# One block for the first stage, a search loop written out, three loads ahead of a branch, one cast moved

## The chip, the cores and the metric

The kernel runs on one core of one Trainium2 chip. The metric is device time in microseconds (us) of one execution. Five engines run their own instruction streams and meet at semaphores: PE (TensorE: PE multiplies, PEld loads the stationary side), DVE (VectorE), ACT (ScalarE), POOL (GpSimd) and SP (SyncE), which issues nearly all DMAs here.

## What is computed

Two layers, each a cross attention and a feed-forward network (FFN) with a residual around it, over x (32 batches of 100 rows, 256 wide) and a context of 1444 rows for each batch:

```python
x = x + L0_xattn(_layernorm(x), W_qkv, W_o, ..., ctx, ctx, 54)   # one head; softmax over the 54 best scores of a row
x = x + L0_ffn(_layernorm(x), gate_w, w1, b1, w2, b2)            # the 2 of 8 experts with the largest summed logits
x = x + L1_xattn(_layernorm(x), ctx, mask, wq, bq, ..., wo, bo)  # 16 heads, rows quantized to 8 bits ahead of wq and wo
x = x + L1_ffn(_layernorm(x), w_gating, w_linear)                # operands rounded to fp8, gelu gate
```

The queries of the first attention are `layernorm(x) @ W_qkv[0:256].T`, scaled by one coefficient made of four scalars (beta_q, beta_k, gate, log_tau). The mask is all zeros, which the kernel finds out at run time.

## The kernel before

The program is a sequence of blocks. In a block each engine has a list of its own; at its end all engines meet at a barrier, and none starts the next block sooner.

**First stage, four blocks** (lines 116 to 370). `prepare_weights` loads the weights, quantizes and turns them, makes the coefficient from the four scalars (ACT waits for these at the head of its list, line 207), and loads x in four quarters (L157) after the weights, the scalars and the bias rows. `norm_stats` takes the statistics of all 32 batches (bn_stats, L269), then one short chain of small operations, a square root on ACT (L289) and a reciprocal (L284). `norm_turn` scales the batches in eight groups of four (L313), PE turns each group (eight transposes, L333) and ACT copies it to XNT (L344). `memory_queries` multiplies each group by the query weight (four products that the trace counts as eight MATMUL records, L359) and ACT copies the result to QT (L369). PE does all transposes, then all products.

**Memory attention** (`memory_attention`, lines 379 to 862). For each batch the context (1408 KB + 36 KB) comes in four buffers (L375, L376), PE turns it (L523), ACT copies it to one tile `ctxT` (L651), PE makes scores (L534), ACT copies them out, and SP stores the turned context to DRAM for the heads (L454). `ctxT` is a single tile, so ACT's copy of batch b+1 waits until the store of batch b has landed:

```python
            def copy_context(b, first=False):
                if not first:
                    act.wait_ge(ct_out, 16 * b)
```

DVE searches the 54th best score of each row (`choose`): 48 MAX8 over pieces (L783), seven rounds over the 384 candidates (L754 to L761), a comparison `short`, whose sum over rows PE makes (`short_rows`, L511, which stands in PE's list behind the next batch's transposes and scores). DVE copies the sum (L793), loads it into a register and branches: a full search where a row came up short, else one semaphore increment (L796 to L799), then the masked weights (L803). Batches 0 to 3 are written out one by one; batches 4 to 31 are a loop of two batches a pass (L811).

**Experts, heads, last FFN.** `head_attention` is one block. SP reads the flag `masked` that tells whether the mask is zero, branches (L1424, L1425) and runs one of two copies of its program; the program begins with the first turned context (L1348), the first rows of queries (L1351) and the second context, which waits for the first to land. In `last_ffn` DVE scales a group (L2003) and rounds it to fp8 (L2010), POOL widens that to bf16 (`cast_rows`, L1967), PE turns it (L1887).

Of the kernel before, what the change touches and what calls it, by code (L numbers as in the profile page):

```python
# [114 lines left out]

def prepare_weights(g, t, w):
# [19 lines left out]
    gate_in, gate_turned = g.sem("gate_in"), g.sem("gate_turned")  # L136
# [3 lines left out]
    with nc.Block() as block:  # L140
        @block.sync
        def _(sp):
# [3 lines left out]
            for n in names:  # L146
                sp.dma_start(raw[n][:], rows_of(src[n])).then_inc(w_in, 16)
            for i, n in enumerate(("beta_q", "beta_k", "gate", "log_tau")):
# [10 lines left out]
            sp.dma_start(raw_gate[:], w["L0_ffn_gate_w"]).then_inc(gate_in, 16)  # L159
            sp.dma_start(raw_b1[:], w["L0_ffn_b1"].rearrange("e (f p) -> (e f) p", p=P)).then_inc(gate_in, 16)  # L160
            sp.wait_ge(rows_in, 16 * 9)
# [13 lines left out]
        def _(dve):  # L175
# [26 lines left out]
            dve.wait_ge(rows_in, 16 * 9)  # L202
# [3 lines left out]
        def _(act):  # L206
            act.wait_ge(s_in, 64)
# [16 lines left out]
            act.activation(t["gT"][:], turned["wk"][:, 0, 0:KC * E].rearrange("p (k e) -> p k e", k=KC), ACT.Copy).then_inc(own_rows, 1)  # L224
            act.activation(t["b1_all"][:], turned["wk"][:, 0, E * FC:2 * E * FC], ACT.Copy).then_inc(own_rows, 1)

        @block.tensor
        def _(pe):
# [21 lines left out]
            pe.wait_ge(gate_in, 32)  # L250
            pe.wait_ge(copied, len(names))
            for k in range(KC):
                pe.transpose(turned["wk"][:, 0, k * E:(k + 1) * E], raw_gate[:, k * P:(k + 1) * P], t["ident"][0:E, 0:E])
            pe.transpose(turned["wk"][:, 0, E * FC:2 * E * FC], raw_b1[:], t["ident"][0:E * FC, 0:E * FC]).then_inc(gate_turned, 1)


def norm_stats(g, t, tag):

    nc = g.nc
    st = g.sb(f"stats_{tag}", [S, B, 6])  # L260
    a, d, v, sd = (g.sb(f"{n}_{tag}", [S, B]) for n in ("msum", "mdiff", "var", "std"))
    chain, var_done, std_done = g.sem(f"stat_chain_{tag}"), g.sem(f"var_done_{tag}"), g.sem(f"std_done_{tag}")
    stat = g.sem(f"stat_{tag}")
    with nc.Block() as block:
        @block.vector
        def _(dve):
            with dve.Fori(0, GROUPS) as gi:
                for j in range(GROUP):
                    dve.bn_stats(st[:, gi * GROUP + j, :], t["X"][:, gi * GROUP + j, :]).then_inc(stat, 1)  # L269
            dve.wait_ge(stat, B)  # L270
            ch = Chain(dve, chain)

            dve.tensor_tensor(a[:], st[:, :, 1], st[:, :, 4], ALU.add).then_inc(chain, 1)
            dve.tensor_tensor(d[:], st[:, :, 1], st[:, :, 4], ALU.subtract).then_inc(chain, 1)
            dve.tensor_tensor(v[:], st[:, :, 2], st[:, :, 5], ALU.add).then_inc(chain, 1)
            ch.n = 3
            dve.wait_ge(chain, 3)
# [12 lines left out]


def norm_turn(g, t, tag, out, f8=False):

    nc = g.nc
    dt, ident = (BF16, t["identb"]) if f8 else (F32, t["ident"])
    if f8:
# [1849 lines left out]
```

## Time and profile before

| what | us |
|---|---|
| runs shown: median, lowest, highest | 3217.2, 3216.94, 3220.46 |
| the profiled execution's own time | 3221.87 |
| its span, first to last instruction | 3220.1 |
| PE busy | 2917.4 (91%) |
| DVE busy | 1978.0 (61%) |
| ACT busy | 1648.3 (51%) |
| POOL busy | 714.0 (22%) |

The profile is one execution. Its own time is 1.8 us more than its span (start and end around it) and 4.7 us more than the median of the runs shown. A row of the timeline gives an instruction's start, its time, its engine, line and tiles, and in brackets how long the engine sat idle just before it and what ended that. PEclk is the clock that TensorE was granted as a share of the full 2.4 GHz; 0.50 is its lower level of 1.2 GHz.

### The profile page before, as it was taken

To read this page: it belongs to the slowest core of one execution; us is meant where nothing else is said; L and a number is where in the kernel's file an instruction comes from. 1 tells how busy PE (TensorE), PEld (TensorE's weight loads), DVE (VectorE), ACT (ScalarE), POOL (GpSimd) and SP (SyncE) were. 2 spreads that over 40 slices of the span, in tenths; PEclk is the share of its full clock that TensorE was granted. 3 is DMA by queue.
4 is the path that set the end of the run, shared out by engine and by line. 5 is a ranking of instruction groups with operands and counts; after the bars stand their busy time and mean duration, and the time that the engine had idled before them with its cause. 6 is when DMAs were issued, how large, how long until landed. Compare 5 with 4: busy or idle time off the path is not lost. (4 is left out here: it accounts for less than half of the span.)

```text
span 3220.1 us, 78844 instructions
## 1 busy us (share of the span) xinstructions
PE 2917.4 (91%) x29424; PEld 1971.1 (61%) x29424; DVE 1978.0 (61%) x5707; ACT 1648.3 (51%) x2573; POOL 714.0 (22%) x818
## 2 busy tenths in 40 slices
PE   3699969988999995899999999999999999999967
PEld 2466646666666663466666666666666666666645
DVE  3477888882444445565656566665656666565758
ACT  2455535542243443455556565555556555555567
POOL 0010101110000002322323232232323233232227
PEclk6899989987999997999999999999999999999989
DMA  2555535532011012545354444535354453535321
GB/s 65 179 193 197 198 132 205 190 114 94 22 46 30 25 32 80 142 108 133 87 134 103 118 125 113 130 92 134 98 124 118 114 129 96 139 89 130 79 66 42
DMA packets 117024, 358.03 MB, mean 111 GB/s; under 512 B 12019, under 2 KB 43695, under 8 KB 108335
## 3 DMA queue, kind: packets, MB, share of 16 engines
q1 hardware_dynamic: 116782, 354.37, 39.2%
q8 instruction: 206, 3.38, 0.5%
q14 instruction: 36, 0.29, 0.0%
HBM read 143.82 MB, written 68.55 MB: 66 GB/s over the span
## 5 line engine op out<-in xcount | busy, mean ns | idle before, releaser
L1699 DVE TENSOR_REDUCE block_max<-front 100x1 f32<-100x512 f32 (+1 forms) x1536 | 961.2, 653 | 686.2 <-PE front L1469 682.2
L1627 ACT ACTIVATE probs<-hs 128x800 f32<-128x800 f32 (+1 forms) x768 | 619.9, 837 | 100.4 <-PE hs L1505 98.5
L1469 PE MATMUL front<-k_stack,hq_stack 96*100 96x512 bf16 (+1 forms) x1536 | 511.2, 377 | 20.4 <-DVE block_max L1699 13.9
L1676 POOL TENSOR_TENSOR k_rest<-k_rest,k_parts 128x512 f32<-128x512 f32 (+1 forms) x192 | 211.3, 1101 | 1174.2 <-ACT k_parts L1608 1173.3
L1505 PEld LDWEIGHTS hs<-hq_stack,k_stack 99*128 99x128 bf16 x6144 | 355.9, 98 | 104.8 <-ACT probs L1627 12.4
L1505 PE MATMUL hs<-hq_stack,k_stack 99*128 99x100 bf16 x6144 | 404.2, 207 | 3.3 <-ACT probs L1627 2.1
L1457 PE MATMUL front<-wvT,hctxT 128*128 128x256 f32 x1536 | 383.7, 393 | 3.8 <-ACT k_rest L1606 2.2
L1452 PE MATMUL front<-hctxT,wkT 128*128 128x512 f32 (+1 forms) x768 | 358.9, 591 | 20.2 <-DMA hctxT<-context_turned 16.1
L1612 ACT ACTIVATE values<-front 128x512 f32<-128x512 f32 x192 | 114.6, 597 | 462.8 <-PE front L1457 462.8
L1521 PE MATMUL hacc<-probs,values 128*17 128x100 f32 x12288 | 345.8, 251 | 6.1 <-ACT probs L1627 5.6
L1521 PEld LDWEIGHTS hacc<-probs,values 128*17 128x17 f32 x12288 | 247.1, 97 | 164.6 <-issue 136.3
L1457 PEld LDWEIGHTS front<-wvT,hctxT 128*128 128x128 f32 x1536 | 277.3, 190 | 66.9 <-issue 29.5
L1469 PEld LDWEIGHTS front<-k_stack,hq_stack 96*100 96x100 bf16 x1536 | 162.0, 124 | 148.0 <-issue 75.3
L1606 ACT ACTIVATE k_rest<-front,bk 128x512 f32<-128x512 f32 (+1 forms) x192 | 127.2, 662 | 219.3 <-PE front L1452 183.9
L967 PE MATMUL ey<-W,hT 128*100 128x256 f32 x1024 | 226.4, 380 | 0.0
L1681 POOL TENSOR_TENSOR k_parts<-k_rest,k_parts 128x512 bf16<-128x512 f32 (+1 forms) x192 | 211.3, 1100 | 15.3
L555 PEld LDWEIGHTS ov<-attT,ctx 128*128 128x128 f32 (+1 forms) x1536 | 190.2, 197 | 22.1 <-issue 11.0
L1452 PEld LDWEIGHTS front<-hctxT,wkT 128*128 128x128 f32 x768 | 132.6, 192 | 113.3 <-issue 102.7
L955 PE MATMUL up<-XNT,W 128*128 (+1 forms) x512 | 184.6, 507 | 18.6 <-ACT hT L1029 10.6
L555 PE MATMUL ov<-attT,ctx 128*128 128x100 f32 (+1 forms) x1536 | 199.6, 286 | 1.3 <-ACT attT L675 1.3
L967 PEld LDWEIGHTS ey<-W,hT 128*100 128x100 f32 x1024 | 169.5, 167 | 49.7 <-issue 1.4
L783 DVE MAX8 candidates<-scores 100x8 f32<-100x30 f32 (+1 forms) x1536 | 143.0, 173 | 47.3 <-ACT scores L657 47.3
(274 smaller groups left out, 3356.6 us busy)
## 6 DMA issues: line engine op xcount, KB each, us to landing
k_stack<-k_parts SPq DMA_DIRECT2D x384, 361.0 KB, 7.0
context_turned<-ctxT SPq DMA_DIRECT2D x32, 1444.0 KB, 6.9
hctxT<-context_turned SPq DMA_DIRECT2D x32, 1444.0 KB, 11.2
ctx<-in_ctx_dram SPq DMA_DIRECT2D x32, 1408.0 KB
mask<-in_mask_BxSxS_ff_dram SPq DMA_DIRECT2D x32, 564.1 KB
q_stacks<-q_stackT SPq DMA_DIRECT2D x32, 300.0 KB, 2.6
hq_stack<-q_stacks SPq DMA_DIRECT2D x64, 150.0 KB, 2.2
W<-in_L_ffn_w_dram SPq DMA_DIRECT2D x4, 1024.0 KB, 6.0
```

Source lines behind the costliest of these rows:

```text
L555: last = pe.matmul(ov[:, k * P:k * P + S], C[u][0:WIDTH[j], j, k * P:(k + 1) * P], attT[0:WIDTH[j], j, :], start=(j == 0), stop=(j == CHUN ...
L955: last = pe.matmul(up[n % UR][:, 0:GT], t["W1"][:, k, c, f * P:(f + 1) * P], t["XNT"][:, c, bass.ds(gi * GT, GT)], start=(c == 0), stop=(c ...
L967: last = pe.matmul(yp[m % YR][0:S, 0:D], hT[:, k, f, j * S:(j + 1) * S], t["W2"][:, k, f, :], start=(f == 0), stop=(f == FC - 1))
L1452: last = pe.matmul(r[:, 0:m], t["wkT"][:, kk, k * P:(k + 1) * P], CT[1 - u if ahead else u][:, kk, c:c + m], start=(kk == 0), stop=(kk == ...
L1457: last = pe.matmul(r[:, (j % 2) * D:(j % 2 + 1) * D], CT[1 - u if ahead else u][:, kk, j * P:(j + 1) * P], t["wvT"][:, kk, :], start=(kk = ...
L1469: last = pe.matmul(r[0:S, 0:m], QS[u][0:STACK, h, :], KS[u][0:STACK, h, c:c + m], start=True, stop=not masked)
L1505: last = pe.matmul(dst, KSF[u][:, c:c + P], QS[u][:, f * HH + h, :], start=True, stop=not masked)
L1521: last = pe.matmul(acc[z:z + VW, (a // 4) * S:(a // 4 + 1) * S], V[u][:, j, a, :], pr[v % PRS][:, h // HQ, (h % HQ) * S:(h % HQ + 1) * S], ...
L1627: act.activation(pr[v % PRS][0:WIDTH[j], :, :], sc[v % 2][0:WIDTH[j], :, 0:HQ * S], ACT.Exp).then_inc(e_done, 1)
L1676: pool.tensor_tensor(rest, rest, kparts[:, 0, k, c:c + z], ALU.subtract).then_inc(mid_done, 1)
L1681: pool.tensor_tensor(kparts[:, 2, k, c:c + z], rest, kparts[:, 1, k, c:c + z], ALU.subtract).then_inc(split_done, 1)
L1699: dve.tensor_reduce(bmax[:, h, n:n + 1], r[0:S, 0:BLOCKS[n][1]], AX.X, ALU.max).then_inc(free[i % RING], 1)
```

## The change

Five edits in one change.

1. The four blocks of the first stage become one, `prepare_weights`. x comes in quarters with a semaphore each, the first right behind the weights; the scalars and two small FFN weights follow on one semaphore, then the other quarters, then the bias rows. DVE takes statistics a quarter at a time and scales the groups between them; PE turns a group and then multiplies the one before.
2. The first two contexts are loaded at the end of this block's list on SP; the buffers and their semaphores are made earlier for it. In `memory_attention` the two masks and contexts 2 and 3 remain.
3. DVE's loop over batches 4 to 31 is written out.
4. In `head_attention` SP issues the first context, the first query rows and the second context ahead of the flag's load and branch.
5. In `last_ffn` DVE makes the first bf16 cast itself, right after its own fp8 cast; POOL starts with the second.

```diff
 def prepare_weights(g, t, w):
...
+    xt = [[turned[names[u * KC + k]][:].rearrange("p k d -> p (k d)") for k in range(KC)] for u in range(2)]
+    qp = [g.ps(f"q0p{k}", [P, BANK]) for k in range(KC)]
...
+            load_quarter(0)
             for i, n in enumerate(("beta_q", "beta_k", "gate", "log_tau")):
                 sp.dma_start(sc[:, i:i + 1], w[f"L0_xattn_{n}"].partition_broadcast(P)).then_inc(s_in, 16)
+            sp.dma_start(raw_gate[:], w["L0_ffn_gate_w"]).then_inc(s_in, 16)
+            sp.dma_start(raw_b1[:], w["L0_ffn_b1"].rearrange("e (f p) -> (e f) p", p=P)).then_inc(s_in, 16)
+            for q in range(1, 4):
+                load_quarter(q)
...
-            for q in range(4):
-                n = B // 4
-                sp.dma_start(t["X"][:, q * n:(q + 1) * n, :],
-                             w["x"][q * n:(q + 1) * n].rearrange("b s d -> s b d")).then_inc(rows_in, 16)
...
-            sp.wait_ge(rows_in, 16 * 9)
+            for b in range(2):
+                load_context(sp, t["C"][b], w["ctx_2048"], b, t["c_in"][b])
+            sp.wait_ge(rows_in, 16 * 5)
...
+            statistics(0)
+            for q in range(4):
+                inverse(q)
+                scale(2 * q)
+                if q < 3:
+                    statistics(q + 1)
+                scale(2 * q + 1)
...
-            act.wait_ge(s_in, 64)
+            act.wait_ge(s_in, 96)
...
+            deviation(0)
+            for gi in range(GROUPS):
+                copy_rows(gi)
+                if gi % 2 == 0 and gi < GROUPS - 2:
+                    deviation(gi // 2 + 1)
+                if gi:
+                    copy_queries(gi - 1)
+            copy_queries(GROUPS - 1)
...
+            for gi in range(GROUPS):
+                turn_rows(gi)
+                if gi:
+                    queries(gi - 1)
+            queries(GROUPS - 1)
...
-            for u in range(CS):
+            for u in range(2):
+                load_mask(u, u)
+            for u in range(2, CS):
                 load(u, u)
-                if u < 2:
-                    load_mask(u, u)
...
-            with dve.Fori(2, PAIRS) as i:
-                for u in range(2):
-                    choose(i * 2 + u, u)
+            for b in range(4, B):
+                choose(b, b % 2)
...
             def program(masked):
-                load_turned(0, 0, True)
                 load_mask(0, 0, masked)
-                for f in range(2):
-                    load_rows(0, 0, f)
-                load_turned(1, 1)
...
+            load_turned(0, 0, True)
+            for f in range(2):
+                load_rows(0, 0, f)
+            load_turned(1, 1)
             masked = sp.value_load(t["masked"][:].bitcast(U32), min_val=0, max_val=2 ** 31 - 1)
...
-            for gi in range(2):
-                cast_rows(gi)
+            cast_rows(1)
...
                 cast(gi)
+                if gi == 0:
+                    dve.wait_ge(x8_done, 1)
+                    dve.tensor_copy(xb[0][:], x8[0][:]).then_inc(xb_done, 1)
```

`statistics(q)`, `inverse(q)` and `scale(gi)` are the old operations on eight, eight and four batches; `deviation(q)` is the square root on ACT, which in ACT's list stands behind all copies of turned weights; `turn_rows` and `queries` are the old transposes and products.

**Where the order moves.** SP at the start of the first block, from the first load behind the weights on; before:

```order
L149 DMA coef_parts<-in_L_xattn_beta_q_dram 128x1
L149 DMA coef_parts<-in_L_xattn_beta_k_dram 128x1
L149 DMA coef_parts<-in_L_xattn_gate_dram 128x1
L149 DMA coef_parts<-in_L_xattn_log_tau_dram 128x1
L151 DMA bq_row<-in_L_xattn_bq_dram 100x256
L151 DMA bv_row<-in_L_xattn_bv_dram 100x256
L151 DMA bo_row<-in_L_xattn_bo_dram 100x256
L153 DMA bk<-in_L_xattn_bk_dram 128x1x1 x2
L157 DMA X<-in_x_dram 100x8x256 x4
L159 DMA raw_gate<-in_L_ffn_gate_w_dram 8x256
L160 DMA raw_b<-in_L_ffn_b_dram 64x128
```

The same stretch of the change:

```order
L162 DMA X<-in_x_dram 100x8x256
L167 DMA coef_parts<-in_L_xattn_beta_q_dram 128x1
L167 DMA coef_parts<-in_L_xattn_beta_k_dram 128x1
L167 DMA coef_parts<-in_L_xattn_gate_dram 128x1
L167 DMA coef_parts<-in_L_xattn_log_tau_dram 128x1
L168 DMA raw_gate<-in_L_ffn_gate_w_dram 8x256
L169 DMA raw_b<-in_L_ffn_b_dram 64x128
L162 DMA X<-in_x_dram 100x8x256 x3
L173 DMA bq_row<-in_L_xattn_bq_dram 100x256
L173 DMA bv_row<-in_L_xattn_bv_dram 100x256
L173 DMA bo_row<-in_L_xattn_bo_dram 100x256
L175 DMA bk<-in_L_xattn_bk_dram 128x1x1 x2
```

A quarter of x now stands ahead of the four scalars, and the two small FFN weights and the other quarters ahead of the bias rows; four context loads follow the last row shown.

PE after the small FFN weights, where the loops of `norm_turn` and `memory_queries` (each shown once) followed; before:

```order
L326 UNCONDITIONAL_BRANCH
L326 ISA
L330 ISA
L333 MATMUL xt_a<-ident,xn_a 128x100 x8
L329 ISA
L330 ISA
L333 MATMUL xt_a<-ident,xn_a 128x100 x8
L326 REGISTER_ALU
L326 COMPARE_AND_BRANCH
L303 UNCONDITIONAL_BRANCH
```

The change, where `turned_*` are the banks of the turned weights, used again for groups of x:

```order
L344 MATMUL turned_q<-ident,xn_a 128x100 x4
L344 MATMUL turned_o<-ident,xn_a 128x100 x4
L344 MATMUL turned_wk<-ident,xn_a 128x100 x4
L344 MATMUL turned_wv<-ident,xn_a 128x100 x4
L355 MATMUL q0p<-XNT,q0T 128x400 x4
L344 MATMUL turned_q<-ident,xn_a 128x100 x4
L344 MATMUL turned_o<-ident,xn_a 128x100 x4
L355 MATMUL q0p<-XNT,q0T 128x400 x4
L344 MATMUL turned_wk<-ident,xn_a 128x100 x4
L344 MATMUL turned_wv<-ident,xn_a 128x100 x4
L355 MATMUL q0p<-XNT,q0T 128x400 x4
```

Each later group's eight transposes are followed by the products (four in this listing) of the group before, with no barrier between.

SP at the start of `head_attention`; before:

```order
L1424 TENSOR_LOAD masked
L1424 ISA x2
L1425 COMPARE_AND_BRANCH
L1348 DMA hctxT<-context_turned 128x2x1444
L1355 DMA hmask<-in_mask_BxSxS_ff_dram 100x1444
L1351 DMA hq_stack<-q_stacks 96x800 x2
L1348 DMA hctxT<-context_turned 128x2x1444
L1367 DMA k_stack<-k_parts 16x8x1444 x12
```

The change:

```order
L1340 DMA hctxT<-context_turned 128x2x1444
L1343 DMA hq_stack<-q_stacks 96x800 x2
L1340 DMA hctxT<-context_turned 128x2x1444
L1416 TENSOR_LOAD masked
L1416 ISA x2
L1417 COMPARE_AND_BRANCH
L1347 DMA hmask<-in_mask_BxSxS_ff_dram 100x1444
L1359 DMA k_stack<-k_parts 16x8x1444 x12
```

The three kinds of loads moved ahead of the flag's load and the branch; the mask's load, skipped when the flag is zero, and the key stacks stay behind it.

## Rows read from the trace of the kernel before

**Rows 1.** Windows: busy us (count) by engine, PEclk, DMA share, GB/s
```profile
0.00:92.28 92.28, 42.65 (x163) 29.89 (x163) 29.83 (x96) 25.53 (x47) 1.27 (x10) 0.70 0.22 56
...
137.42:720.20 582.78, 514.02 (x3118) 373.38 (x3116) 469.77 (x2315) 286.19 (x488) 60.40 (x88) 0.96 0.48 177
```

**Rows 2.** Timeline, 0 to 36 us: start, us, engine, line, instruction, [idle before]
```profile
8.74 1.08 PE L234 MATMUL turned_q<-ident,raw_q 128*128 128x128 f32 x4 [8.74 <-DMA raw_wv<-in_L_xattn_wv_dram]
...
9.54 0.20 ACT L208 ACTIVATE coef_parts<-coef_parts 128x1 f32<-128x1 f32 x1 [7.52 <-DMA coef_parts<-in_L_xattn_log_tau_dram]
...
14.71 0.38 ACT L222 ACTIVATE wo_row<-turned_o 100x256 f32<-100x256 f32 x1
...
33.58 0.29 DVE L203 TENSOR_SCALAR bq_row<-bq_row 100x256 f32<-100x256 f32 x1 [21.70 <-DMA X<-in_x_dram]
...
35.15 1.28 ACT L289 ACT_TABLE_LOAD   x1 [0.26 <-PEq L140]
```

**Rows 3.** Timeline, 35 to 93 us: statistics, scaling, turning, queries, next block's load
```profile
35.50 10.55 DVE L269 BATCH_NORM_STATS2 stats_a<-X  x32 [1.62 <-PEq L140]
...
47.47 0.35 DVE L284 RECIPROCAL rstd<-std_a 100x32 f32<-100x32 f32 x1 [0.39 <-ACT std_a L289]
...
53.10 2.73 DVE L313 TENSOR_SCALAR xn_a<-X,mean,rstd 100x256 f32 x8 [1.34 <-ACT XNT L344]
...
50.61 2.92 PE L333 MATMUL xt_a<-ident,xn_a 100*128 100x100 f32 x16 [16.06 <-DVE xn_a L313]
...
66.94 24.36 PE L359 MATMUL q0p<-XNT,q0T 128*128 x64 [1.29 <-ACTq L365]
...
92.28 0.37 SPq L375 DMA_DIRECT2D ctx<-in_ctx_dram  x1
```

**Rows 4.** Windows of other stretches, columns as in rows 1
```profile
20.00:25.00 5.00, 0.00 (x0) 0.00 (x0) 0.00 (x0) 0.00 (x0) 0.00 (x0) 0.50 0.69 175
...
67.00:72.00 5.00, 5.00 (x8) 2.69 (x9) 0.00 (x0) 0.59 (x1) 0.00 (x0) 0.50 0.00 0
...
75.00:91.00 16.00, 16.00 (x49) 8.91 (x47) 0.00 (x0) 7.14 (x12) 0.00 (x0) 1.00 0.00 0
...
92.70:121.00 28.30, 11.06 (x44) 6.86 (x44) 8.57 (x60) 4.81 (x7) 0.62 (x2) 0.74 0.90 303
```

**Rows 5.** Timeline, 92 to 137 us: the attention's first batches
```profile
98.91 5.14 PE L523 MATMUL ctr<-ident,ctx 128*128 128x128 f32 x24 [7.61 <-DMA ctx<-in_ctx_dram]
...
122.00 1.09 ACT L651 ACTIVATE ctxT<-ctr 128x512 f32<-128x512 f32 x2 [10.90 <-DMA context_turned<-ctxT]
...
133.88 0.15 DVE L793 COPY short_rows<-at 1x1 f32<-1x1 f32 x1 [7.85 <-PE at L511]
```

**Rows 6.** Timeline, PE at 733 us: eight such transposes, PEclk 1.00
```profile
732.85 0.91 PE L610 MATMUL scores_ps<-ident,work 100*128 100x100 f32 x8
```

**Rows 7.** Timeline, DVE: batch 2, written out; batch 4, in the loop
```profile
172.95 1.72 DVE L803 SCALAR_TENSOR_TENSOR att<-scores,top,att 100x1444 f32<-100x1444 f32 x1 [1.36 <-DVEq L799]
...
209.10 1.72 DVE L803 SCALAR_TENSOR_TENSOR att<-scores,top,att 100x1444 f32<-100x1444 f32 x1 [1.10 <-DVEq L799]
```

**Rows 8.** Waits of DVE, 190 to 722 us: total, times, longest
```profile
DVE att L803 <- DVEq L799: 30.6, 28, 1.4
```

**Rows 9.** Heads' start: SP's branch (ns; start in us), then timeline
```profile
L1425 SPq COMPARE_BRANCH  x1: 50/50/50, 1256.9 to 1256.9; - x1
...
1256.25 0.41 DVE L1801 MEMSET hctxT<- 128x184 f32 x2 [7.02 <-PEq L906]
...
1259.65 0.66 SPq L1348 DMA_DIRECT2D hctxT<-context_turned  x1
...
1268.18 12.67 PE L1452 MATMUL front<-hctxT,wkT 128*128 128x512 f32 x24 [16.11 <-DMA hctxT<-context_turned]
```

**Rows 10.** Last FFN: timeline at 3108 us; DVE's casts of line 1197 (ns)
```profile
3108.27 1.04 POOL L1967 CAST xb_d<-x_d 100x1024 bf16<-100x1024 fp8e4 x1 [101.06 <-DVE x_d L2010]
...
L1197 DVE CAST ffw_b<-ffw_f x2: 1229/2123/3017, 828.6 to 856.6; 128x2048 bf16<-128x2048 fp8e4 x1, 128x4096 bf16<-128x4096 fp8e4 x1
```

More of the change, by code:

```diff
@@ L113, in rows_of @@
     return w.rearrange("(c p) k -> p c k", p=P)
+QUARTER = B // 4
 def prepare_weights(g, t, w):
@@ L249, in _ @@
                 last.then_inc(row_done, 1)
-            pe.wait_ge(gate_in, 32)
-            pe.wait_ge(copied, len(names))
+            pe.wait_ge(s_in, 96)
             for k in range(KC):
[L253 to L277, printed above, removed]
-            dve.tensor_scalar(t["mean"][:], a[:], 0.5, None, ALU.mult).then_inc(chain, 1)
-            ch.n = 4
-            ch.link(dve.scalar_tensor_tensor(out=d[:], in0=d[:], scalar=0.25, in1=d[:], op0=ALU.mult, op1=ALU.mult))
-            dve.scalar_tensor_tensor(out=v[:], in0=v[:], scalar=1.0 / D, in1=d[:], op0=ALU.mult,
-                                     op1=ALU.add).then_inc(var_done, 1)
-            dve.wait_ge(std_done, 1)
-            ch.link(dve.reciprocal(t["rstd"][:], sd[:]))
-        @block.scalar
-        def _(act):
-            act.wait_ge(var_done, 1)
-            act.activation(sd[:], v[:], ACT.Sqrt, bias=t["ln_eps"][:]).then_inc(std_done, 1)
@@ L347, in memory_queries @@
-def memory_queries(g, t):
-    nc = g.nc
-    qp = [g.ps(f"q0p{k}", [P, BANK]) for k in range(KC)]
-    q_full, q_free = g.sem("q0_full"), g.sem("q0_free")
-    with nc.Block() as block:
-        @block.tensor
-        def _(pe):
-            with pe.Fori(0, GROUPS) as gi:
-                for o in range(KC):
-                    pe.wait_ge(q_free, gi * KC + o + 1)
-                    for k in range(KC):
-                        last = pe.matmul(qp[o][:, 0:GT], t["q0T"][:, k, o * P:(o + 1) * P], t["XNT"][:, k, bass.ds(gi * GT, GT)],
+                pe.transpose(qp[0][:, k * E:(k + 1) * E], raw_gate[:, k * P:(k + 1) * P], t["ident"][0:E, 0:E])
@@ L360, in _, with queries @@
+            def queries(gi):
+                pe.wait_ge(xt_copied, (gi + 1) * KC)
+                for o in range(KC):
+                    if gi:
+                        pe.wait_ge(q_free, (gi - 1) * KC + o + 1)
+                    elif o == 0:
+                        pe.wait_ge(own_rows, 4)
+                    for k in range(KC):
+                        last = pe.matmul(qp[o][:, 0:GT], t["q0T"][:, k, o * P:(o + 1) * P], t["XNT"][:, k, gi * GT:(gi + 1) * GT],
                                          start=(k == 0), stop=(k == KC - 1))
@@ L361, in _ @@
                     last.then_inc(q_full, 1)
-        @block.scalar
-        def _(act):
-            act.sem_inc(q_free, KC)
-            with act.Fori(0, GROUPS) as gi:
-                for o in range(KC):
-                    act.wait_ge(q_full, gi * KC + o + 1)
-                    act.activation(t["QT"][:, o, bass.ds(gi * GT, GT)], qp[o][:, 0:GT], ACT.Copy,
-                                   scale=t["coef"][:, 0:1]).then_inc(q_free, 1)
+            for gi in range(GROUPS):
+                turn_rows(gi)
+                if gi:
+                    queries(gi - 1)
@@ L385, in memory_attention @@
     ctx, mask = w["ctx_2048"], w["mask_BxSxS2_ff0"]
-    C = [g.sb(f"ctx{u}", [P, CHUNKS, D]) for u in range(CS)]
+    C = t["C"]
     CT = g.sb("ctxT", [P, KC, L])
@@ L423, in memory_attention @@
     sum_ps, mask_ps = at[1], ov
-    c_in = [g.sem(f"c_in{u}") for u in range(CS)]
+    c_in = t["c_in"]
     m_in = [g.sem(f"m_in{u}") for u in range(2)]
@@ L810, in _ @@
             choose(3, 1)
-            with dve.Fori(2, PAIRS) as i:
-                for u in range(2):
-                    choose(i * 2 + u, u)
+            for b in range(4, B):
+                choose(b, b % 2)
             invert(B - 1, 1)
```

121 lines of the change are left out of this document (67 added, 54 removed).

## The prediction

> **What bounds the kernel now.** I read the windows by stage first, then the timeline of the stages that the change touches, then the waits. Up to 92.28 us PE is busy 42.65 us and DVE 29.83 [rows 1]: nothing is near its limit, the work stands one behind another. The timeline says why. x arrives last: DVE sits 21.70 us for it, until 33.58 [rows 2]. Then statistics, scaling with turning, and queries follow as three blocks, the last over at 91.30, and 0.98 us later the next block's first load is issued [rows 3]. The attention then starts cold: PE's first transposes wait for a context until 98.91, ACT waits 10.90 us, to 122.00, for the store of the first turned context, and DVE waits 7.85 us for PE, to 133.88 [rows 5]. From there to 720.20 DVE is the bound: of 582.78 us it is busy 469.77 [rows 1], and most of the rest is latency inside its own chain, of which the branch is the largest piece, 30.6 us in 28 batches [rows 8]. So what the start saves moves all later work earlier, and what is added to a batch's chain on DVE is paid in full. In the heads' start PE waits 16.11 us for a load that SP issues late [rows 9]; in the last FFN PE's first transposes stand behind POOL's cast [rows 10].
>
> **The first block, new.** I work out when each engine could end it.
> - x's first quarter (800 KB, 0.82 MB) stands behind the weights, which have landed at 8.74 [rows 2]. x alone moves at 175 GB/s [rows 4]: 4.7 us, to 13.4. The scalars follow; they now land 0.8 us after the weights (9.54 against 8.74 [rows 2]), and with two small loads more I take 2 us: 15.4, where ACT starts, instead of 9.54.
> - ACT's list of weight copies took 9.54 to 15.09 [rows 2], 5.6 us; two small copies 0.5; the table load for the square root 1.28 [rows 2]: 22.8. The square root with its hop and the reciprocal take 0.39 + 0.35 [rows 3], scaling four batches 2.73 / 2 = 1.4 [rows 3]: the first group is scaled at 24.9. DVE's own side is ready sooner: statistics of a quarter are 8 x 10.55 / 32 = 2.64, plus the small chain, from 46.05 to 47.08, 1.03 [rows 3], so 3.7 in all.
> - Group 1 follows the next quarter's statistics: 24.9 + 3.7 + 1.4 = 30.0. From here PE has work without a break. Turning a group takes it 2.92 / 2 = 1.46 us now [rows 3] and 0.91 where PEclk is 1.00 [rows 6]; a group's queries 5.0 us at 0.50 and 16 x 8 / 49 = 2.6 at 1.00 [rows 4]. Now the queries run at 0.50 from 66.94 to 72 and at 1.00 by 75 [rows 3, 4], after some 5 us of unbroken work; I take the same, so to 35.1 PE does one turn and 3.6 of 5.0 us of the first queries; the rest, at full rate, 0.7; then six turns and seven queries, 5.5 + 18.2 = 23.7: 59.5. One last copy and the barrier, 0.98: **60.5**. DVE's supply of two groups is 3.7 + 2.7 + 0.5 = 6.9 us, PE's demand 2 x 3.5 = 7.0, so PE, just, is the later one. The other quarters (14 us), the bias rows and two contexts (2.96 MB at 303 GB/s [rows 4], 9.8 us) land by about 43 us, inside this.
>
> The next block starts at 60.5 instead of 92.28: **-31.8 us**. Bounds: PE never leaves the lower clock, 30.0 + 7 x 6.5 + 5.0 + 1.0 = 81.5 (-10.8); the scalars come 4 us sooner and PE is at the upper clock throughout, 26 + 28 + 1 = 55 (-37).
>
> **The attention's start.** Two contexts have landed, so PE starts 98.91 - 92.28 = 6.6 us sooner in the block. The store that ACT waits for stands behind all loads in the DMA queues: 28.3 us at 303 GB/s are 8.57 MB [rows 4]; without two contexts it is 5.6 MB, 18.5 us, so the store lands **9.8 us** sooner in the block, and the 10.90 us wait shrinks. Behind it come the second batch's scores and, in PE's list, `short_rows`, for which DVE waits; DVE itself would be ready 7.85 us sooner [rows 5] by its own chain now and 6.6 more then, so it doesn't cut this. Bounds: 0 (PE's list late for another reason) and 9.8.
>
> **The loop written out.** The operations of a batch are the same, and the waits of DVE name none at the loop's turn, so nothing is won there. What differs is the gap from the sum's copy to the masked weights, through load and branch: 1.36 us in batch 2, written out (one of three, all of 1.35 or more), 1.10 in batch 4, the first pass of the loop [rows 7]; over the loop (30.6 - 1.4) / 27 = 1.08 [rows 8]. 27 of the 28 batches branch past the full search: 27 x 0.28 = **+7.5 us**, slower. Bounds: 0, if these three paid for something else at the start, and +16, if three or four jumps also pay a far fetch (below). The Trainium skill, "Runtime: NRT & Kernel Launch", section on instruction fetch mechanics, says that a taken branch to a place outside two fetched pages stalls for a fetch, and that kernels for this reason prefer full unrolling. Row and rule point opposite ways here, since the branch of each batch remains and only the loop's own goes: by the rule the term would be 0 or a little below, and the time that of the first rival.
>
> **The heads' start.** SP's branch is at 1256.9, its first load at 1259.65; the barrier is over by 1256.25, where DVE starts [rows 9]. Issued there, the load lands 3.4 us sooner and PE, which waits for nothing else, starts **3.4 us** sooner. The flag's load and the branch then stand behind the second context's wait (some 8 us); the next thing on SP, the first key stack, isn't due for another 10, so their cost is hidden there. Bounds: 0 and -3.4.
>
> **The last FFN.** POOL's cast takes 1.04 us between DVE's and PE's work [rows 10]. DVE's casts of the same kind take 1229 ns for 2048 elements and 3017 for 4096 [rows 10], 0.6 to 0.75 for 1024: with the hop about **-0.4**. DVE's next group is not in yet, so nothing of DVE's is delayed.
>
> **Sum:** -31.8 - 9.8 + 7.5 - 3.4 - 0.4 = -37.9. Against the profiled execution's 3221.87 that is 3184; it lies 4.7 above the median of the runs, so against 3217.2: **3179 us**.
>
> **Rivals.**
> 1. Writing out costs nothing, as the skill's rule has it: -45.4, **3172**. For it: only three batches show the price, all in the stage's first 80 us. Against: batch 4 runs for the first time too and has 1.10 [rows 7].
> 2. PE stays at the lower clock through the first block: 81.5 instead of 60.5, so -16.9, **3200**. For it: the turns alone take 1.46 us a group now, not 0.91 [rows 3, 6]. Against: the queries alone rose to 1.00 [rows 4] and are three quarters of the new mix's time.
> 3. The attention's start gains nothing: the store or PE's list is late for another reason, -28.1, **3189**.
> 4. Slower: every branch of the written-out code pays a fetch as SP's jump does, 1259.65 - 1256.95 = 2.7 us [rows 9]. 28 x 2.7 = 76 in place of 7.5: +31, **3248**. It decides from (37.9 + 7.5) / 28 = 1.6 us a batch. Against: 1.36 in the trace.
> 5. The new block doesn't overlap: a quarter's statistics, square root and scaling wait in the end for PE's last group each time, and the two shares add: 24.9 + 4 x 6.9 + 4 x 7.0 + 1 = 81.5 again, **3200**. Against: two buffers for scaled groups lie between DVE and PE.
>
> **Numbers.** Forecast 0.55, rival 1 0.20, rival 2 0.08, rival 3 0.07, rival 4 0.03, rival 5 0.07. The range goes from rival 1 with the first block at its lower bound (5.5 us sooner), 3166, to rival 3 with the scalars 5 us later and nothing won at the heads' start (3.4), 3197; it leaves out rivals 2, 4 and 5, 0.18. A measurement of this kernel tells about 0.2%, 6.4 us, from no change: faster 0.96, same 0.01, slower 0.03.
>
> **What would show it.** In the changed profile: ACT's first Exp near 15 us; the first scaled group near 25; the block's end near 60 with PEclk 1.00 from about 35; the first `short_rows` copy on DVE near 92 instead of 133.88; a gap of 1.36 ahead of each masked-weights step, and batches 0.28 us further apart than in the loop; the first load of the heads at once behind the barrier. A block's end beyond 75, gaps over 1.6 us in most batches, or a DVE that waits for PE in every batch would make the prediction wrong.

## The result and the profile after

| | median us | runs | ratio to before, 95% interval |
|---|---|---|---|
| before | 3217.07 | 3215.46 to 3220.46 | |
| changed | 3173.87 | 3171.87 to 3175.03 | 0.9864 [0.9847, 0.9881] |

The change wins 43.2 us; 3179 was forecast. The profiled execution of the changed kernel took 3171.87 (span 3169.7), so the two profiled executions lie 50.0 apart. Where the other 6.8 come from stands below.

**By stage.** The windows of the first stage and of the attention from its first batch's end on, as in [rows 1] (the clock's records begin at 32.4 us in this trace, so the 1.00 of the first row says nothing of the time before):

```profile
0.00:57.45 57.45, 37.83 (x163) 25.85 (x163) 32.13 (x117) 24.16 (x50) 1.27 (x10) 1.00 0.46 142
...
93.18:674.95 581.77, 511.05 (x3118) 370.35 (x3118) 469.83 (x2313) 285.69 (x488) 60.45 (x89) 0.96 0.48 178
```

The first stage lasts 57.45 us instead of 92.28, with the same 163 products: 34.83 less. The attention's window is 581.77 instead of 582.78.

**The first block.** Timeline of ACT, DVE, PE and SP, in the columns of [rows 2]:

```profile
15.01 0.20 ACT L262 ACTIVATE coef_parts<-coef_parts 128x1 f32<-128x1 f32 x1 [12.98 <-DMA raw_b<-in_L_ffn_b_dram]
...
19.40 1.28 ACT L284 ACT_TABLE_LOAD   x1
...
21.27 1.38 DVE L246 TENSOR_SCALAR xn_a<-X,mean,rstd 100x256 f32<-100x256 f32 x4
...
26.03 1.38 DVE L246 TENSOR_SCALAR xn_a<-X,mean,rstd 100x256 f32<-100x256 f32 x4
...
28.85 2.92 PE L355 MATMUL q0p<-XNT,q0T 128*128 128x400 f32 x4
...
37.39 2.88 PE L355 MATMUL q0p<-XNT,q0T 128*128 128x400 f32 x8
...
57.45 0.67 SPq L442 DMA_DIRECT2D mask<-in_mask_BxSxS_ff_dram  x2
```

ACT waits 12.98 us for the last of the six small loads and starts at 15.01; its copies are done at 19.40, and the table load follows. The first group is scaled from 21.27 to 22.65. The second one starts at 26.03 only, behind the next quarter's statistics. PE has work without a break from 27.46. Of the first group's eight queries, the first four take 2.92 us at 28.85; at 37.39 all eight of a group take 2.88, so PE has come to its upper rate by then. The next block's first issue is at 57.45.

**The attention's start**, rows that answer to [rows 5]:

```profile
57.65 1.07 PE L516 MATMUL ctr<-ident,ctx 128*128 128x128 f32 x8 [1.09 <-ACTq L683]
...
77.38 1.08 ACT L644 ACTIVATE ctxT<-ctr 128x512 f32<-128x512 f32 x2 [8.84 <-DMA context_turned<-ctxT]
...
89.92 0.15 DVE L786 COPY short_rows<-at 1x1 f32<-1x1 f32 x1 [6.08 <-PE at L504]
```

Counted from the next block's first issue, the store for which ACT waits lands at 19.9 us (29.7 before), and the first `short_rows` copy on DVE is at 32.5 (41.6 before).

**The written-out loop.** Timeline of DVE at the masked weights of batches 0, 2 and 31, then its waits of this kind in all batches; they answer to [rows 7, 8]:

```profile
91.44 1.72 DVE L796 SCALAR_TENSOR_TENSOR att<-scores,top,att 100x1444 f32<-100x1444 f32 x1 [1.38 <-DVEq L792]
...
128.38 1.72 DVE L796 SCALAR_TENSOR_TENSOR att<-scores,top,att 100x1444 f32<-100x1444 f32 x1 [1.08 <-DVEq L792]
...
673.22 1.72 DVE L796 SCALAR_TENSOR_TENSOR att<-scores,top,att 100x1444 f32<-100x1444 f32 x1 [1.08 <-DVEq L792]
```

```profile
DVE att L796 <- DVEq L792: 33.6, 31, 1.4
```

Batch 0 has a gap of 1.38 us, batch 2 has 1.08 where it had 1.36, and every later batch that takes the branch 1.06 to 1.10. From the first `short_rows` copy to the last masked weights it is 583.30 us, and was 718.47 - 133.88 = 584.59.

**Heads' start and last FFN**, as in [rows 9, 10]:

```profile
1213.26 0.41 DVE L1793 MEMSET hctxT<- 128x184 f32 x2 [7.02 <-PEq L898]
...
1213.15 0.63 SPq L1340 DMA_DIRECT2D hctxT<-context_turned  x1
...
1221.16 12.83 PE L1444 MATMUL front<-hctxT,wkT 128*128 128x512 f32 x24 [12.08 <-DMA hctxT<-context_turned]
```

```profile
3058.79 1.38 DVE L1994 TENSOR_SCALAR xn_d<-X_last,mean,rstd 100x256 f32<-100x256 f32 x4 [2.26 <-DMA X_last<-x_after_heads]
...
3060.93 0.69 DVE L2041 CAST xb_d<-x_d 100x1024 bf16<-100x1024 fp8e4 x1
...
3061.68 0.85 PE L1879 MATMUL xt_d<-identb,xb_d 100*128 100x100 bf16 x8 [11.12 <-DVE xb_d L2041]
```

SP issues the first load with the barrier's end, and PE starts 7.90 us after DVE's first instruction of the block (11.93 before). In the FFN, PE's transposes start 2.89 us after the first scaling (3.27 before).

**Two stages that the change doesn't touch** moved too. The windows of the last batch's 48 products with the context and of the FFN's first 20 us, in the changed kernel:

```profile
678.10:688.70 10.60, 10.60 (x48) 9.98 (x48) 10.07 (x35) 1.56 (x2) 0.00 (x0) 0.55 0.00 0
...
3053.00:3073.00 20.00, 8.03 (x44) 3.94 (x44) 11.25 (x32) 10.19 (x19) 3.42 (x5) 0.65 0.50 165
```

The same stretches in the kernel before:

```profile
723.30:731.50 8.20, 8.12 (x48) 7.66 (x48) 7.67 (x28) 1.60 (x3) 0.00 (x0) 0.74 0.00 0
...
3100.00:3120.00 20.00, 8.52 (x37) 4.23 (x38) 9.88 (x29) 8.34 (x14) 4.08 (x5) 0.50 0.50 163
```

The 48 products take 10.60 us at a granted clock of 0.55, against 8.12 at 0.74; from the last masked weights to the heads' barrier the changed kernel gave back 2.26 us. In the FFN the clock is 0.65 against 0.50, and from PE's first transposes there to the end of the span it won 2.7 us.

### The profile page after: what moved, and what is told of

Its sections match the earlier page's. It is cut to its first block and busy times, and to the rows that moved or that the text cites. A ratio compares the mean times of both kernels' runs of the same rounds, so it can differ in the third digit from the quotient of the medians.

```text
span 3169.7 us, 77964 instructions
## 1 busy us (share of the span) xinstructions
PE 2907.1 (92%) x29424; PEld 1962.7 (62%) x29424; DVE 1980.7 (62%) x5729; ACT 1644.9 (52%) x2576; POOL 711.8 (22%) x817
## 3 DMA queue, kind: packets, MB, share of 16 engines
q1 hardware_dynamic: 116782, 354.37, 39.6%
## 5 line engine op out<-in xcount | busy, mean ns | idle before, releaser
L1021 ACT ACTIVATE hT<-up,b 128x400 f32<-128x400 f32 x128 | 75.2, 593 | 188.7 <-PE up L947 187.7
```

## The experiments

The numbers are those that the expectations use; the experiments on VectorE's loop come first. Every ratio is to the kernel before, timed on the same chip (medians of 3215.85 to 3217.71). "Instruction 570" and the like count VectorE's instructions in the built program.

| kernel | median us | ratio, 95% interval |
|---|---|---|
| 1 changed, loop back | 3260.98 | 1.0134 [1.0118, 1.0150] |
| 2 before, loop written out | 3224.60 | 1.0021 [1.0012, 1.0030] |
| 10 before, moved by 32 instructions | 3297.10 | 1.0256 [1.0240, 1.0271] |
| 9 as 1, moved by 48 | 3295.16 | 1.0245 [1.0229, 1.0260] |
| 12 as 1, moved by 224 | 3179.16 | 0.9886 [0.9870, 0.9903] |
| 11 as 2, moved by 32 | 3219.75 | 1.0005 [0.9996, 1.0014] |
| 3 changed, contexts late | 3184.00 | 0.9892 [0.9878, 0.9906] |
| 4 changed, heads' loads late, cast on POOL | 3176.48 | 0.9872 [0.9856, 0.9887] |
| 5 changed, scalars first | 3171.02 | 0.9859 [0.9844, 0.9874] |
| 6 changed, two groups scaled first | 3168.67 | 0.9853 [0.9838, 0.9868] |
| 7 changed, four contexts early | 3165.97 | 0.9842 [0.9828, 0.9855] |
| 8 changed, 5 to 7 together | 3160.73 | 0.9825 [0.9812, 0.9839] |

### Experiment 1: the changed kernel with its loop back

```diff
-            for b in range(4, B):
-                choose(b, b % 2)
+            with dve.Fori(2, PAIRS) as i:
+                for u in range(2):
+                    choose(i * 2 + u, u)
```

> The changed kernel with VectorE's loop over batches 4 to 31 put back, all else as changed. Recorded term: a batch in the loop has a gap of 1.08 us ahead of its masked weights, a written-out one 1.36, so the loop back would win 27 x 0.28 = 7.5 us against the changed kernel (3174 to 3166). Present theory, from the changed kernel's trace (1.06 to 1.10 us in every written-out batch after the first): the gap hangs on neither form, and the time is the same within 2 us, or about 1.3 us longer, since from the first short_rows copy to the last masked weights the changed kernel took 583.30 us and the one before 584.59. If having a loop in VectorE's code at all makes the batches ahead of it slower, batches 1 to 3 read 1.35 to 1.40 us again here; if not, 1.06 to 1.10.

Measured: 3260.98. The recorded term and the later theory are both off by more than 80 us: without this edit the change would be slower than the kernel before. The waits of DVE from 60 to 760 us and its timeline at one turn of the loop:

```profile
DVE candidates L776 <- issue: 60.1, 13, 5.2
```

```profile
464.64 0.08 DVE L796 DVE_READ_ACCUMULATOR att<-scores,top,att 100x1 f32 x1
...
469.81 4.48 DVE L776 MAX8 candidates<-scores 100x8 f32<-100x30 f32 x48 [5.09 <-issue]
```

Thirteen times, at the loop's turn, DVE stands some 5 us with nothing in the trace that it waits for. The DMA queue that fetches VectorE's instructions tells what it is (packets, MB, share; from 230 to 700 us); first in this kernel, then in the kernel before:

```profile
q14 instruction: 54, 0.44, 0.3%
```

```profile
q14 instruction: 1, 0.01, 0.0%
```

Packets of 8 KB: 54 here, some five a turn, and one before. Two of them move within the standstill shown. The loop's code is fetched anew at every turn; before, it stayed where it was. The 60.1 us at the turns, 17.2 more of DVE's waits for PE in `short_rows` (33.2 instead of 16.0), 6.5 more ahead of `eighth` (the reduction of the 48 pieces' results, L781) and 3.3 more in the gaps make 87.1, the whole difference. The batches 1 to 3 kept 1.10, 1.08 and 1.07, so a loop behind them doesn't make the 1.36.

### Experiment 2: the kernel before with its loop written out

The edit is that of experiment 1 the other way round.

> The kernel before with only VectorE's loop written out. Recorded term: 7.5 us slower than before (3217 to 3225). Present theory: no change within 2 us, or about 1.3 us faster; gaps of batches 4 to 31 of 1.06 to 1.10. Batches 0 to 3 tell what made 1.36: if they still read 1.35 to 1.74, it is something that lies ahead of them in the program or their place in it; if they fall to 1.06 to 1.10, it was the loop behind them.

Measured: 3224.60, 6.9 slower, which is the recorded term's number. Timeline of DVE at the masked weights of batches 2 and 7:

```profile
167.65 1.72 DVE L803 SCALAR_TENSOR_TENSOR att<-scores,top,att 100x1444 f32<-100x1444 f32 x1 [1.36 <-DVEq L799]
...
259.28 1.72 DVE L803 SCALAR_TENSOR_TENSOR att<-scores,top,att 100x1444 f32<-100x1444 f32 x1 [1.08 <-DVEq L799]
```

Batches 0 to 6 have 1.35 to 1.74 us, from batch 7 on it is 1.07 to 1.09. So the term's number is met by luck: only three batches more have the longer gap, and in all batches together the gaps are 36.0 us instead of 35.1. From the first `short_rows` copy to the last masked weights it is 593.75 us, and was 584.59; most of the 9.2 are pauses of some 0.36 us inside a batch's chain, at a place that differs from batch to batch, and waits for PE. So the same edit is worth -87 us in one kernel and +7 in the other, and the operations of a batch are the same in both. What differs is where they stand: the new first block makes VectorE's code ahead of the attention 32 instructions longer. The loop begins at instruction 570 in the kernel before and at 602 in experiment 1.

### Experiments 10, 9 and 12: the place alone

```diff
+            place = g.sem("place")
+            for _ in range(32):
+                dve.sem_inc(place, 1)
             dve.sem_inc(y_done, 1)
             choose(0, 0, None)
```

32 in experiment 10 (kernel before), 48 and 224 in experiments 9 and 12 (both with experiment 1's loop).

> The kernel before with 32 semaphore increments ahead of VectorE's first batch, where it waits 47.3 us for scores, and nothing else; its loop over batches 4 to 31 then begins at instruction 602 instead of 570, as in the first experiment. Theory of place: every turn of the loop pays some 5 us, and with what follows from it the loss is that of the first experiment against the changed kernel, 87 us: 3217 to about 3304, with some 4 packets of VectorE's instruction queue a turn. Rival: the cost of the first experiment came from the straight code ahead of the loop in place of two earlier loops: 3217 here.

Measured: 3297.10, 80 us slower for 32 instructions that do nothing. DVE's waits and its instruction queue from 230 to 700 us:

```profile
DVE candidates L783 <- issue: 46.9, 10, 5.3
```

```profile
q14 instruction: 53, 0.43, 0.3%
```

This is experiment 1's picture in the old kernel: 53 packets, 10 waits of some 5 us, batches some 23.0 and 19.5 us apart in turn. So neither the new first block nor the code ahead of the loop makes the cost, but the loop's place.

> The changed kernel with VectorE's loop back, as in the first experiment (3261 us, 5.09 us without a releaser at every turn of the loop, 54 packets of VectorE's instruction queue between 230 and 700 us against 1 in the kernel before), and 48 semaphore increments ahead of VectorE's first batch, where it waits 22.70 us for scores anyhow; they move the loop 48 instructions further along in its code. Theory now: the loop's place in the code makes the cost. Its 301 instructions begin at 570 in the kernel before and at 602 in the first experiment; two blocks of 256 instructions hold them at the first place and not at the second. At 650 two blocks hold them again: the time is that of the changed kernel within 3 us (3174; 87 less than in the first experiment), no turn waits 5 us, and the queue shows 4 packets or fewer between 230 and 700 us. Rival: the cost comes with the loop's register arithmetic behind straight code, wherever it stands: 3261 again.

Measured: 3295.16; it got worse. Timeline of DVE at one turn:

```profile
229.33 0.08 DVE L796 DVE_READ_ACCUMULATOR att<-scores,top,att 100x1 f32 x1
...
233.64 0.65 DVE L776 MAX8 candidates<-scores 100x8 f32<-100x30 f32 x6 [4.22 <-issue]
...
238.83 3.92 DVE L776 MAX8 candidates<-scores 100x8 f32<-100x30 f32 x42 [4.54 <-issue]
```

Now DVE stands twice at a turn, 4.22 and 4.54 us. The place decides again, but my arithmetic of two blocks, by which 650 is as good as 570, fell. Ahead of the second standstill only six of the 48 MAX8 of a batch have run.

> The changed kernel with VectorE's loop back and 224 semaphore increments ahead of its first batch (about 10 us or less of work, in a wait of 22.70 us), so that the loop begins at instruction 826: 256 beyond its place in the kernel before (570, where its turns cost nothing), where the first experiment had it at 602 (5 us a turn, 3261) and the ninth at 650 (twice some 5 us a turn, 3295). If good and bad places come again every 256 instructions, this one is as good as 570: 3174 within 4 us, and at most 4 packets of VectorE's instruction queue between 230 and 700 us. If the loop's cost grows with what straight code lies ahead of it, or places don't come again in that way: 3255 to 3300.

Measured: 3179.16, against 3260.98 for the same code 224 instructions nearer the start. DVE's first `short_rows` copy, and its instruction queue from 230 to 700 us:

```profile
94.31 0.15 DVE L786 COPY short_rows<-at 1x1 f32<-1x1 f32 x1 [0.28 <-PE at L504]
```

```profile
q14 instruction: 1, 0.01, 0.0%
```

One packet, no wait at the turns. It is 5.3 us slower than the changed kernel. In the profiled executions 4.4 us are there at the first copy (94.31 against 89.92), since the 224 increments took longer than the wait that they were to lie in; from there to the last masked weights it is 588.12, against 583.30 in the changed kernel and 584.59 in the kernel before, where the loop stands at 570. So the place 256 instructions further on is a good one again. The Trainium skill, "Runtime: NRT & Kernel Launch", section on instruction fetch mechanics, gives blocks of 256 instructions, two of them held, and a stall for a taken branch out of these two; the period, the fetches and the stall at the turn agree with it. That 301 instructions at 650, which by my count lie in two blocks, stall twice doesn't follow from it as I applied it.

The traces suggest where the count went wrong. In experiment 9 the second standstill stands ahead of the seventh MAX8, instruction 658 of the built program; in experiment 1 the wait of 0.46 us ahead of `eighth` (L781) stands at instruction 658 too. So a block of code seems to begin there. And the traces list instructions that the built program doesn't: a MATCH_VALUE_LOAD with each MATCH_REPLACE8 and a DVE_READ_ACCUMULATOR with the masked weights, 13 a batch, full search included. If each takes a place in the code, the loop is 327 long, and with a block's begin at 658 and one every 256 places from there it lies in two blocks where it begins at 570 or 826 and in three at 602 or 650. That fits all four places; it was worked out afterwards, and no run tested it.

### Experiment 11: the written-out loop at the new place

The edits of experiments 2 and 10 together.

> The kernel before with VectorE's loop written out (3224.6 us in the second experiment, 7 more than before; gaps of 1.74, 1.40, 1.36, 1.35, 1.37, 1.50, 1.47 us ahead of the masked weights in batches 0 to 6 and 1.07 to 1.09 from batch 7 on), and 32 semaphore increments ahead of the first batch, so that each batch's code stands at the same place as in the changed kernel. If the place makes the gap of 1.36, batches 1 to 6 read 1.06 to 1.10 as in the changed kernel, and the time falls by 2 to 7 us, to 3218 to 3222. If the two loops that VectorE runs earlier make it (the first block's statistics and scaling, gone in the changed kernel), the gaps stay at 1.35 to 1.5 and the time at 3224.

Measured: 3219.75, 4.9 less than in experiment 2 (their intervals just overlap). Timeline of DVE, batch 2:

```profile
169.51 1.72 DVE L803 SCALAR_TENSOR_TENSOR att<-scores,top,att 100x1444 f32<-100x1444 f32 x1 [1.09 <-DVEq L799]
```

Batches 1 to 6 have 1.07 to 1.10, with both earlier loops still in the program. The gap of 1.36 is one of place too. In the loops that fetch (experiments 1, 9 and 10) about every second batch has 1.40 to 1.45 again. In experiment 12, where the code stands as in the kernel before but 256 further on, batches 0 to 3 have 1.74, 1.40, 1.48 and 1.44 again.

### Experiment 3: contexts loaded late

```diff
             for b in range(2):
-                load_context(sp, t["C"][b], w["ctx_2048"], b, t["c_in"][b])
...
-            for u in range(2):
-                load_mask(u, u)
-            for u in range(2, CS):
+            for u in range(CS):
                 load(u, u)
+                if u < 2:
+                    load_mask(u, u)
```

> The changed kernel with all four contexts loaded in the attention again, none in the first block. The recorded reasoning: the attention's first transposes wait some 6.6 us for a context and the store of the first turned context lands 9.8 us later in the block, so the time is 9 to 10 us longer than the changed kernel's (3174 to 3183.5), and ACT's wait for that store, now 8.84 us, is back near 11. Rival: the masks, which go out first in the changed kernel, or PE's list set the start, and only 0 to 3 us come back.

Measured: 3184.00, 10.1 more. Timeline of PE, ACT and DVE at the attention's start:

```profile
64.47 5.51 PE L514 MATMUL ctr<-ident,ctx 128*128 128x128 f32 x24 [7.84 <-DMA ctx<-in_ctx_dram]
...
87.16 1.09 ACT L642 ACTIVATE ctxT<-ctr 128x512 f32<-128x512 f32 x2 [10.13 <-DMA context_turned<-ctxT]
...
99.98 0.15 DVE L784 COPY short_rows<-at 1x1 f32<-1x1 f32 x1 [7.66 <-PE at L502]
```

PE waits for a context, ACT 10.13 us for the store, DVE 7.66 for PE: the rows of the kernel before, in the new kernel. The edit is worth what the store's earlier landing is worth.

### Experiment 4: heads' loads behind the branch, cast on POOL

```diff
-            load_turned(0, 0, True)
...
             with sp.If(masked > 0):
...
             def program(masked):
+                load_turned(0, 0, True)
...
-            cast_rows(1)
+            for gi in range(2):
+                cast_rows(gi)
```

> The changed kernel with the heads' first loads behind the mask flag's branch again, and the last FFN's first cast on POOL again; the two lie far apart in the trace and are read apart. Recorded terms: 3.4 us for the loads (from the barrier's end to PE's first product 11.9 us instead of 7.9), 0.4 us for the cast (from the start of the first scaling to PE's first transposes 3.27 us instead of 2.89): 3.8 together, 3174 to 3178. Rival: SP's later list catches up (key stacks, second context), and by the end of the heads less than 1 us of the 3.4 is left.

Measured: 3176.48, 2.6 more, which the intervals don't tell from nothing. The trace does. DVE and PE at the heads' start, DVE and PE in the last FFN:

```profile
1211.97 0.41 DVE L1793 MEMSET hctxT<- 128x184 f32 x2 [7.01 <-PEq L898]
...
1223.31 12.86 PE L1444 MATMUL front<-hctxT,wkT 128*128 128x512 f32 x24 [15.50 <-DMA hctxT<-context_turned]
...
3060.76 1.38 DVE L1995 TENSOR_SCALAR xn_d<-X_last,mean,rstd 100x256 f32<-100x256 f32 x4 [2.43 <-DMA X_last<-x_after_heads]
...
3064.02 0.85 PE L1879 MATMUL xt_d<-identb,xb_d 100*128 100x100 bf16 x8 [11.67 <-POOL xb_d L1959]
```

From the barrier to PE's first product it is 11.34 us, 3.44 more than in the changed kernel, and at the heads' last store 3.08 of these are left (1841.85 us after the barrier's end, against 1838.77). From the first scaling to PE's transposes it is 3.26, 0.37 more.

### Experiments 5 to 8: what was still to be had

Experiment 5 issues the scalars, the gate's rows and b1 ahead of x's first quarter and lets ACT wait for the scalars alone. Experiment 6:

```diff
                 scale(2 * q)
+                scale(2 * q + 1)
                 if q < 3:
                     statistics(q + 1)
-                scale(2 * q + 1)
```

Experiment 7, with the mask tiles made earlier as the contexts' are, and the loads in the attention gone:

```diff
-            for b in range(2):
+            for b in range(4):
                 load_context(sp, t["C"][b], w["ctx_2048"], b, t["c_in"][b])
+                if b < 2:
+                    sp.dma_start(t["mt"][b][:], w["mask_BxSxS2_ff0"][b]).then_inc(t["m_in"][b], 16)
```

> The changed kernel with the four scalars, the gate's rows and b1 issued ahead of x's first quarter, and ACT waiting for the scalars alone. In the changed kernel ACT waits 12.98 us, until 15.01, for the last of these six loads, and its list ends at 19.38, later than DVE's statistics need. Theory: ACT starts near 10.5 and ends its list near 16; x's first quarter is held up little, since the weights fill the queues until 9.9 anyway, so the first group is scaled near 19.7 instead of 22.65, and the time falls by 2.5 to 3 us (3174 to 3171). Rival: the six issues, which took SP from 4.29 to 9.95, hold x's first quarter back as long as they take, it lands 4 to 5 us later, and the time is the same or up to 2 us longer.

> The changed kernel with DVE scaling a quarter's second group ahead of the next quarter's statistics. In the changed kernel PE turns group 0 at 22.71 and waits for group 1 until 27.46, since 3.5 us of statistics stand between; then it runs without a break. Theory: group 1 follows 1.4 us behind group 0, PE starts its unbroken work near 24.2 instead of 27.5, and the block ends some 3 us earlier: 3174 to 3171. Rival: the square root of the next quarter, behind which ACT's copies of group 1 stand, now comes later than PE needs it, and what is won at the start is lost in the middle of the block: 0 to 1 us.

> The changed kernel with the first block loading all four contexts and the first two masks, not two contexts alone; the attention issues no load ahead of its first store. In the changed kernel the queues are empty from about 46 us until the attention's first issue at 57.45, ACT waits 8.84 us for the store of the first turned context, and DVE 6.08 for PE behind it. Theory: the store lands about 8 us sooner in the block, DVE's wait falls to some 0.3 us, and the time by 5 to 6 us: 3174 to 3168.5. Rival: the loads reach into the attention's start all the same, or PE's list is late for another reason: 0 to 2 us.

> The changed kernel with the three edits of the runs beside this one together: scalars first, second group scaled ahead of the statistics, all four contexts and two masks early. If each theory holds and they lie one behind another, 2.75 + 3 + 5.5 = 11 us: 3174 to 3163. Rival: with the first block shorter by 6 us, the contexts and masks have not landed when the attention starts (they need until about 60 us at 300 GB/s, and the block would end near 51), so the store waits for them again and 4 to 6 us of the 11 are lost: 3168.

Measured: 3171.02, 3168.67, 3165.97 and 3160.73. The intervals of 5 to 7 overlap with that of the changed kernel, so these are read from the traces. In experiment 5 ACT starts at 9.46, the first group is scaled from 18.55, and the attention's first transposes start at 54.57 (57.65 in the changed kernel): 3.1 us sooner, near what was expected. Experiment 6, the timeline of DVE and of PE's first transposes in the attention:

```profile
21.47 2.67 DVE L246 TENSOR_SCALAR xn_a<-X,mean,rstd 100x256 f32<-100x256 f32 x8
...
55.62 1.06 PE L516 MATMUL ctr<-ident,ctx 128*128 128x128 f32 x8 [1.09 <-ACTq L683]
```

Both groups of the first quarter are scaled in one piece, and the block ends 2.0 us sooner, between theory and rival. The time fell by 5.2 us, more than either: DVE's first `short_rows` copy comes 4.5 us sooner, since DVE waits 3.62 us for PE ahead of it instead of 6.08, and why that wait shrank was not tested. Experiment 7, ACT and DVE at the attention's start:

```profile
71.32 1.08 ACT L642 ACTIVATE ctxT<-ctr 128x512 f32<-128x512 f32 x2 [0.40 <-DMA context_turned<-ctxT]
...
86.50 0.14 DVE L784 COPY short_rows<-at 1x1 f32<-1x1 f32 x1 [0.28 <-PE at L502]
```

ACT waits 0.40 us for the store instead of 8.84, DVE 0.28 for PE instead of 6.08, as expected. Counted from PE's first transposes in the attention, DVE's first copy comes 5.8 us sooner; counted from the start of the program it is 3.4, since the first block of this execution lasted 2.4 us longer, and ACT's list in it started 1.7 us later already, ahead of any load that the edit adds. Experiment 8, ACT and DVE in the first block, PE and DVE in the attention:

```profile
10.01 0.20 ACT L264 ACTIVATE coef_parts<-coef_parts 128x1 f32<-128x1 f32 x1 [7.99 <-DMA coef_parts<-in_L_xattn_log_tau_dram]
...
18.91 2.67 DVE L248 TENSOR_SCALAR xn_a<-X,mean,rstd 100x256 f32<-100x256 f32 x8
...
53.05 1.06 PE L514 MATMUL ctr<-ident,ctx 128*128 128x128 f32 x8 [1.09 <-ACTq L681]
...
79.51 0.15 DVE L784 COPY short_rows<-at 1x1 f32<-1x1 f32 x1 [0.28 <-PE at L502]
```

The block ends 4.6 us sooner than in the changed kernel, and the first `short_rows` copy comes 10.4 sooner (79.51 against 89.92). DVE doesn't wait for PE here either, so the rival, loads that have not landed, is out. The time is 13.1 us below the changed kernel's, 11 expected: this version beats both, 0.9825 [0.9812, 0.9839].

## Why the prediction was right and where it was wrong

**The first block**, -31.8: the two profiles give -34.8. On the new side, the block ended at 57.45 instead of 60.5, and most of it lies in ACT's list: I took 5.6 + 0.5 us, from a run in which the list waited for PE's products; here it started 5.5 us later, the products lay ready, and it took 4.4. From the second group's scaling to the end it is 30.0 us, 30.5 were forecast. On the old side the base was unlucky: x landed at 33.58 in the profiled execution, but at 28.61, 29.52 and 31.26 in experiments 2, 10 and 11, whose first stage is the same; their next block begins at 86.91, 87.64 and 89.41, 88.0 in the mean. Against that the term is -30.5, and these 4.3 us, with 1.6 at the attention's start, are most of the 6.8 between the two profiles' difference and the medians'.

**The attention's start**, -9.8: the store landed 9.8 us sooner in the block, as worked out; DVE got 9.1 of it. Experiment 3 gives 10.1 from the other side. In the three other profiles DVE's first copy comes 40.1, 39.6 and 40.1 us after the next block's first issue, not 41.6; against their mean it is -7.5.

**The loop written out**, +7.5: this is the step that failed. The changed kernel shows -1.3 (583.30 against 584.59 us), and six more profiles with the same written-out code (experiments 3 to 8) took 582.07 to 585.48, so the form is worth nothing here that can be told from nothing. I took the gap of 1.36 for a property of written-out code, from batches 0 to 3, which happened to be all the written-out code that there was; 1.10 I took for one of the loop. It is one of where the code stands (experiments 2 and 11). The first rival had the number, 0, but nothing in the prediction asked where the loop stands: in the kernel before the same edit costs 6.9 us, and in the changed one it saves 87, because the first block's new code moves the loop to a place where each turn fetches (experiments 1 and 10). I priced the edits one by one and added them up; these two don't add.

**The heads' start**, -3.4: -4.0 in the two profiles, 3.44 in experiment 4. **The cast**, -0.4: -0.38, and 0.37 in experiment 4.

**The rivals.** PE did come to its upper rate, at 32.4 us by the clock's records, within the first group's queries (2), the attention's start did gain (3), no branch paid 2.7 us (4), and the block overlaps (5).

**The sum.** With the loop's term at -1.3 instead of +7.5 the forecast would have been 3170; the median is 3173.87. Against the three other profiles of the old first stage, the first block and the attention's start give 1.3 and 2.3 us less than forecast, which is what lies between. So the median is 5 us from the forecast because a miss of 8.8 us one way was partly made up by 3.6 the other way; that part is luck. Left open: whether the count of 327 instructions and the begin at 658 hold, why the fetching takes some five packets a turn, and what makes the 0.28 us of a gap in the early batches, other than that it goes with the place.

## What to carry to other kernels

Code has a place: before a loop is kept or written out, look whether its turns show waits without a releaser and packets on that engine's instruction queue, and look again after any edit that lengthens the code ahead of it, since 32 instructions cost 80 us here. A difference between two forms that stand at two places is no price of the form. And take the base of a term from more than one execution where a late load sets it.

## What was not expected of the hardware

- A loop of VectorE, 301 instructions in the built program, runs without fetches where it begins at instruction 570 or 826, with a standstill of 4.6 us in the mean at each turn at 602, and with two of 4.2 at 650.
- Written-out code is fetched as it runs, 24 packets from 230 to 700 us in the changed kernel, and nearly all of it is hidden there: from batch 2 on three batches are 0.1 to 0.5 us longer, and all others but the one with the full search follow each other at 17.92 to 17.94. With the code 32 instructions nearer the start (experiment 2, 25 packets), the same stretch from first copy to last masked weights is 10.5 us longer.
- The same first stage had x landed at 28.61 to 33.58 us in four executions, and the same 48 products took 8.12 or 10.60 us by the granted clock of 0.74 or 0.55.
